# Attention outputs: halves added by transfers, projected in 64-row tiles half a unit later, and V placed head by head

**Profiler page.** How to read it: one execution, slowest core, us unless ns; L and a number is a source line. 1 busy time by engine, 2 the same in 40 slices (tenths; PEclk the granted TensorE clock), 3 DMA queues, 4 the chain that set the end, 5 groups by cost and what they waited for, 6 DMA issues and landing times. The chain is left out here.

```text
span 1476.6 us, 64919 instructions
## 1 busy us (share of the span) xinstructions
PE 1374.9 (93%) x26885; PEld 909.4 (62%) x26885; DVE 1326.9 (90%) x1587; ACT 1034.5 (70%) x1683; POOL 512.7 (35%) x490
## 2 busy tenths in 40 slices
PE   6599999999999999999999999999999999983587
PEld 3256666666666666666666666666666666552465
DVE  8398999999999999999999999999999999995896
ACT  4477777777777777777777777777777777762353
POOL 4312233223322333233222332233222332457686
PEclk8799999999999999999999999999999999996899
DMA  6625555455554444455555554555544444520000
GB/s 198 156 60 130 132 128 125 122 126 128 125 125 120 120 114 115 110 128 135 131 128 133 129 126 122 125 127 126 126 122 124 117 117 95 130 59 1 0 29 29
DMA packets 138884, 165.84 MB, mean 112 GB/s; under 512 B 21696, under 2 KB 100736, under 8 KB 138832
## 3 DMA queue, kind: packets, MB, share of 16 engines
q1 hardware_dynamic: 136848, 160.21, 43.9%
q0 software_dynamic: 1840, 4.52, 1.1%
q10 hardware_dynamic: 144, 0.39, 0.1%
HBM read 9.85 MB, written 4.19 MB: 10 GB/s over the span
## 5 line engine op out<-in xcount | busy, mean ns | idle before, releaser
L726 ACT ACTIVATE weights<-scores,low 128x1024 f32<-128x1024 f32 x512 | 587.3, 1147 | 249.3 <-DVE low L784 245.2
L797 DVE STREAM_TRANSPOSE p_turned<-weights 128x2048 f32<-128x2048 f32 x256 | 589.7, 2303 | 0.0
L905 PE MATMUL s_ps<-k_set,q_set 32*64 32x512 f32 x8192 | 537.6, 600 | 28.1 <-DMA k_set<-stage 14.9
L784 DVE CUSTOM_DVE_ANT_0 scores<-s_ps,strip 128x1024 f32<-128x1024 f32 x384 | 453.4, 1204 | 84.6 <-PE s_ps L905 76.7
L924 PE MATMUL o_ps<-p_turned,v 32*64 32x256 f32 x16384 | 475.6, 375 | 2.9 <-DVE p_turned L797 1.9
L924 PEld LDWEIGHTS o_ps<-p_turned,v 32*64 32x64 f32 x16384 | 416.5, 131 | 92.7 <-issue 57.9
L635 POOL TENSOR_TENSOR y_out<-y_out,row_inv 128x512 f32<-128x512 f32 x128 | 133.1, 1040 | 716.5 <-ACT y_out L711 716.5
L905 PEld LDWEIGHTS s_ps<-k_set,q_set 32*64 32x64 f32 x8192 | 192.3, 132 | 219.6 <-issue 143.7
L772 DVE TENSOR_REDUCE low<-scores 128x1 f32<-128x1024 f32 x128 | 155.9, 1218 | 21.0 <-ACT scores L746 16.5
L638 POOL TENSOR_TENSOR x_sb<-x_sb,y_out 128x512 f32<-128x512 f32 x128 | 165.1, 1290 | 10.1
L864 PEld LDWEIGHTS o_ps<-wout_gated,o_t 128*128 128x128 f32 x1024 | 121.6, 192 | 43.9 <-issue 40.3
(11 more groups left out here) (117 smaller groups left out, 710.3 us busy)
## 6 DMA issues: line engine op xcount, KB each, us to landing
q_set<-stage SPq DMA_DIRECT2D x512, 64.0 KB, 2.1
k_set<-stage SPq DMA_DIRECT2D x512, 64.0 KB, 2.0
v<-v_stage SPq DMA_DIRECT2D x64, 384.0 KB, 4.6
h_unit<-hT SPq DMA_DIRECT2D x32, 512.0 KB, 5.2
v<-v_stage SPq DMA_DIRECT2D x32, 512.0 KB, 3.4
v<-v_stage SPq DMA_DIRECT2D x64, 256.0 KB, 4.6
v<-v_stage SPq DMA_DIRECT2D x64, 128.0 KB, 4.5
x_sb<-x_in SPq DMA_DIRECT2D x4, 512.0 KB, 6.7
```

The lines of the kernel that those rows point to most:

```text
L726: nc.scalar.activation(weights[:, r, :], scores[:, s % SLOTS, :], ACT.Exp, scale=scale, bias=low[:, r:r + 1], accum_out=row_sum[:, s:s + 1 ...
L784: nc.vector.tensor_tensor_reduce(out=scores[:, s % SLOTS, :], in0=s_ps[:, s % SLOTS, :], in1=strip[a][:, first:first + T], scale=-1.0, sca ...
L797: nc.vector.transpose(p_turned[:, run, i % QT:i % QT + 2, :].rearrange("p s k -> p (s k)"), weights[:, i % SCORE_RING:i % SCORE_RING + 2, ...
L905: last = nc.tensor.matmul(s_ps[DH * side:DH * side + DH, t % SLOTS, half * HALF:(half + 1) * HALF], q_set[a][rows, dims, at:at + DH], k_se ...
```

**Starting point.**

| | us |
|---|---|
| time, median of 3 runs (lowest to highest) | 1486.22 (1483.15 to 1488.02) |
| the profiled execution's own time | 1478.42 |
| its span in the profile | 1476.6 |
| TensorE busy, whole span | 1374.9 |
| VectorE busy, whole span | 1326.9 |
| ScalarE busy, whole span | 1034.5 |
| GpSimd busy, whole span | 512.7 |
| window 600 to 1000 us: TensorE, VectorE, ScalarE, GpSimd busy | 399.56, 373.45, 303.58, 118.37 |
| window 1300 to 1400 us: the same | 54.77, 77.54, 38.66, 67.46 |

**Task.**

```python
B, T, D, H, DH = 4, 1024, 128, 16, 64
mod = (silu(c) @ wmod).reshape(B, 6, 1, D)            # sa, ca, ga, sb, cb, gb
ga = (2 * (ga >= 0) - 1) * maximum(abs(ga), 0.25)     # gb likewise
h = layernorm(x) * (1 + ca) + sa
qkv = (h @ w_qkv.T).reshape(B, T, DH, 3, H).transpose(3, 0, 4, 1, 2)
scores = einsum('bhid,bhjd->bhij', q, k) * DH ** -0.5 + rel_bias[j - i + T - 1]
attn = softmax(scores)
out = einsum('bhij,bhjd->bhid', attn, v)              # o, per head
x = x + ga * (out.transpose(0, 2, 1, 3).reshape(B, T, H * DH) @ w_out.T)
h = layernorm(x) * (1 + cb) + sb
x = x + gb * ffn(h)                                   # fp4 linear, silu(gate) * up, fp4 linear
```

**Change tried.**

- ScalarE copies each run's product into one of two `o_t` buffers. A new step on GpSimd, `sum_outputs`, issues two software transfers that accumulate: for the first four query tiles they add the upper 64 partitions to the lower, for the other four the lower to the upper.
- `write_outputs` projects such a run with contractions over 64 rows instead of 128: the two halves of the array take four tiles each, alternating.
- A run's y pieces are written half a unit later, in step 10 and in step 2 of the unit after next. The inverse row sums move from steps 2 and 10 to 6 and 14. From unit 29 (`LN2_UNIT`) on, where the second norm begins, the early places are kept. Unit 1 is unrolled as well.
- The gated output weights are two tiles, one for each head. V is placed head by head: 14 transfers of a unit instead of 7, and the first head's may start before the second head's run of the unit before is through.
- The scratch area for software transfers is set to 8192 bytes.

```diff
@@ -59,14 +59,17 @@
 PV_STEPS = {4: (1, 0, 7), 6: (1, 7, 16), 12: (0, 0, 7), 14: (0, 7, 16)}
-PIECES = ((0, "v", 0, 0, 0), (0, "v", 1, 1, 0), (2, "y", 0, 2, -1), (2, "y", 1, 3, -1),
+
+PIECES = ((0, "v", 0, 0, 0), (0, "v", 1, 1, 0), (2, "y", 2, 2, -2), (2, "y", 3, 3, -2),
           (8, "q", 0, 0, 1), (8, "q", 1, 1, 1), (8, "k", 0, 2, 1),
-          (10, "k", 1, 0, 1), (10, "y", 2, 1, -1), (10, "y", 3, 3, -1))
+          (10, "k", 1, 0, 1), (10, "y", 0, 1, -1), (10, "y", 1, 3, -1))
+EARLY = {(2, "y", 2): ("y", 0, -1), (2, "y", 3): ("y", 1, -1), (10, "y", 0): ("y", 2, -1), (10, "y", 1): ("y", 3, -1)}
 FIRST_PIECES = (("q", 0, 0), ("q", 1, 1), ("k", 0, 2), ("k", 1, 3))
 LAST_PIECES = ((STEPS, "y", 0, 2), (STEPS, "y", 1, 3), (STEPS + 4, "y", 2, 2), (STEPS + 4, "y", 3, 3))
 LAST_PV = STEPS + 2
-INVERT_STEP = {2: 1, 10: 0}
+INVERT_STEP = {6: 1, 14: 0}
+INVERT_EARLY = {2: 1, 10: 0}
 DRAIN = 13
 Y_BUFFERS = 2
...
@@ -93,38 +96,67 @@
 W_COLS = 2 * IC * D + I
-def pieces_at(u, s):
-
-
-    listed = [(t, what, i, bank, u + offset) for t, what, i, bank, offset in PIECES
-              if not isinstance(u, int) or 0 <= u + offset < UNITS]
+def pieces_of(u):
+
+
+    listed = []
+    for t, what, i, bank, offset in PIECES:
+        if isinstance(u, int) and u == LN2_UNIT and (t, what, i) == (10, "y", 0):
+
+            listed += [(10, "y", 2, 1, u - 1), (10, "y", 3, 3, u - 1)]
+        elif isinstance(u, int) and u > LN2_UNIT and (t, what, i) in EARLY:
+            what, i, offset = EARLY[t, what, i]
+            listed.append((t, what, i, bank, u + offset))
+        elif not (isinstance(u, int) and (not 0 <= u + offset < UNITS or u == LN2_UNIT and t == 10 and what == "y")):
+            listed.append((t, what, i, bank, u + offset))
+            if isinstance(u, int) and u == LN2_UNIT and (t, what, i) == (2, "y", 3):
+                listed += [(2, "y", 0, 0, u - 1), (2, "y", 1, 1, u - 1)]
     if isinstance(u, int) and u == UNITS - 1:
         listed += [(t, what, i, bank, u) for t, what, i, bank in LAST_PIECES]
+    return listed
+
+
+def pieces_at(u, s):
+
+
     return [(what, i, bank, n, pieces_before(u) + place + 1)
-            for place, (t, what, i, bank, n) in enumerate(listed) if t == s]
+            for place, (t, what, i, bank, n) in enumerate(pieces_of(u)) if t == s]
 def pieces_before(u):
-    if isinstance(u, int) and u == 0:
-        return len(FIRST_PIECES)
-    none_yet = sum(1 for p in PIECES if p[4] < 0)
-    return len(FIRST_PIECES) - none_yet + len(PIECES) * u
+    if isinstance(u, int):
+        return len(FIRST_PIECES) + sum(len(pieces_of(n)) for n in range(u))
+    return len(PIECES) * u + (pieces_before(2) - len(PIECES) * 2)
+
+
+def outputs_before(u):
+
+
+    if isinstance(u, int):
+        return sum(1 for n in range(u) for p in pieces_of(n) if p[1] == "y")
+    return GROUPS * u + (outputs_before(2) - GROUPS * 2)
+
+
+def outputs_until(u, s):
+
+    return outputs_before(u) + sum(1 for p in pieces_of(u) if p[1] == "y" and p[0] <= s)
 def written(u, what, i):
-    return pieces_before(u) + 1 + [p[1:3] for p in PIECES if p[4] >= 0 or u > 0].index((what, i))
+    return pieces_before(u) + 1 + [p[1:3] for p in pieces_of(u)].index((what, i))
 def units(engine, slot, drain):
-    for s in range(STEPS):
-        slot(0, s)
-    with engine.Fori(1, LN2_UNIT) as u:
+    for u in range(2):
+        for s in range(STEPS):
+            slot(u, s)
+    with engine.Fori(2, LN2_UNIT) as u:
         for s in range(STEPS):
             slot(u, s)
     for u in range(LN2_UNIT, UNITS - 1):
...
@@ -494,7 +526,7 @@
         w_pair = sb["w_pair"]
         h_unit = sbuf("h_unit", [P, T])
         wout_pair = sbuf("wout_pair", [P, 2, D])
-        wout_gated = sbuf("wout_gated", [P, 2 * D])
+        wout_gated = [sbuf(f"wout_gated{a}", [P, D]) for a in range(2)]
         strip = [sbuf(f"strip{a}", [P, STRIP]) for a in range(2)]
         scores = sbuf("scores", [P, SLOTS, T])
         weights = sbuf("weights", [P, SCORE_RING, T])
...
@@ -503,7 +535,7 @@
         row_inv = sbuf("row_inv", [P, 2, QT])
         y_out = sbuf("y_out", [P, Y_BUFFERS, GROUP * D])
         p_turned = sbuf("p_turned", [P, 2, QT, T])
-        o_t = sbuf("o_t", [P, QT, QUADS * QUAD])
+        o_t = [sbuf(f"o_t{a}", [P, QT, QUADS * QUAD]) for a in range(2)]
         stage = sbuf("stage", [P, 2, T])
         v_stage = sbuf("v_stage", [P, 2, QT, DH])
...
@@ -574,18 +607,20 @@
                                                        stage[rows, 1, side * HALF:(side + 1) * HALF]
                                                        ).then_inc(qk_placed[a], 16)
-                def place_v(n):
-                    sync.wait_ge(v_staged, 2 * n + 2)
-                    sync.sem_inc(sync_passed, 1)
+                def place_v(n, a):
+                    if a == 0:
+                        sync.wait_ge(v_staged, 2 * n + 2)
+                        sync.sem_inc(sync_passed, 1)
                     if not (isinstance(n, int) and n == 0):
-                        sync.wait_ge(pv_done, 8 * 2 * n)
+                        sync.wait_ge(pv_done, 8 * (2 * n - 1 + a))
+                        sync.sem_inc(sync_passed, 1)
                     for turn in range(QUADS):
                         edge = QUAD * turn
-                        sync.dma_start(v_set[edge:P, turn, :, :, :],
-                                       v_stage[0:P - edge, :, :, :]).then_inc(v_placed, 16)
+                        sync.dma_start(v_set[edge:P, turn, a, :, :],
+                                       v_stage[0:P - edge, a, :, :]).then_inc(v_placed[a], 16)
                         if turn > 0:
-                            sync.dma_start(v_set[0:edge, turn, :, :, :],
-                                           v_stage[P - edge:P, :, :, :]).then_inc(v_placed, 16)
+                            sync.dma_start(v_set[0:edge, turn, a, :, :],
+                                           v_stage[P - edge:P, a, :, :]).then_inc(v_placed[a], 16)
                 def place(n):
                     if not (isinstance(n, int) and n == 0):
...
@@ -593,7 +628,8 @@
                     sync.dma_start(h_unit[:, :], hT[:, bass.ds((n % B) * T, T)]).then_inc(h_copied, 16)
                     place_qk(n, 0)
                     place_qk(n, 1)
-                    place_v(n)
+                    place_v(n, 0)
+                    place_v(n, 1)
                 place(0)
                 with sync.Fori(1, UNITS) as n:
...
@@ -610,19 +646,17 @@
                                           strip[a][:, CORNER - 1:CORNER].to_broadcast([P, T])
                                           ).then_inc(strip_ready[a], 1)
-                def gate_wout(n):
+                def gate_wout(n, a):
                     hp, b = n // B, n % B
                     if b == 0:
                         if hp > 0:
-                            pool.wait_ge(wout_ready, n)
+                            pool.wait_ge(wout_ready[a], n)
                         for half in range(2):
-                            nc.gpsimd.dma_start(wout_pair[DH * half:DH * half + DH, :, :],
-                                                wout_t[:, 2 * hp:2 * hp + 2, :]).then_inc(wout_loaded, 16)
-                        pool.wait_ge(wout_loaded, 32 * (hp + 1))
-                    for a in range(2):
-                        last = nc.gpsimd.tensor_tensor(wout_gated[:, a * D:(a + 1) * D], wout_pair[:, a, :],
-                                                       gates[:, 0, b, :], ALU.mult)
-                    last.then_inc(wout_ready, 1)
+                            nc.gpsimd.dma_start(wout_pair[DH * half:DH * half + DH, a, :],
+                                                wout_t[:, 2 * hp + a, :]).then_inc(wout_loaded, 16)
+                        pool.wait_ge(wout_loaded, 32 * (2 * hp + a + 1))
+                    nc.gpsimd.tensor_tensor(wout_gated[a][:, :], wout_pair[:, a, :], gates[:, 0, b, :],
+                                            ALU.mult).then_inc(wout_ready[a], 1)
                 def residual(n, j):
                     group = GROUPS * n + j
...
@@ -637,6 +671,16 @@
                     pool.wait_ge(added, group + Y_BUFFERS)
                     nc.gpsimd.tensor_tensor(tiles, tiles, y, ALU.add).then_inc(added, 1)
+                def sum_outputs(run):
+
+                    pool.wait_ge(o_t_done, run + 1)
+                    outputs = o_t[run % 2]
+                    for half in range(2):
+                        own, other = (slice(DH * h, DH * h + DH) for h in (half, 1 - half))
+                        tiles = slice(half * GROUP, half * GROUP + GROUP)
+                        nc.gpsimd.dma_start(outputs[own, tiles, :], outputs[other, tiles, :],
+                                            accum_op=ALU.add).then_inc(o_summed[run % 2], 16)
+
                 def load_weights(hp, parts, loaded, in_place):
                     nc.gpsimd.dma_start(w_pair[:, parts, :],
```

(85 more changed lines are left out.)

**Predicted.** It took TensorE, VectorE and ScalarE to be tied by two score slots, with products waiting for ScalarE's y copies. 10 us won in the steady units less 7 lost in the last gave 1483 us, range 1460 to 1499.

**Outcome.** Run time went up by 1.5%.

The change made the kernel slower: 1509.15 us median of 4 runs (1503.78 to 1516.43), against 1485.72 us (1483.15 to 1488.02) before, ratio 1.0146 with a 95% interval of 1.0093 to 1.0200. The two profiled executions took 1478.42 us before and 1516.43 us after, so the profiles lie 38.0 us apart and the medians 23.4 us; the last point of "Why the prediction was wrong" comes back to this.

The account below looks back on a forecast made before the run.

Parts of the forecast that it names:

- That the time saved on the projections stays off the path: Steady units: products wait for ScalarE's y copies, so of 1.95 us matmul time saved a unit only 0.24 us is won.
- V's part: Steady units: V's transfers starting earlier win perhaps as much again as the 0.24 us a unit.
- That the last four units lose 5 to 10 us: Last units: y waits for two software transfers, 3.3 us each, 7 us exposed after the last; GpSimd may issue late.
- The way to the slower side: Last four units: GpSimd issues sums late, TensorE waits some 4 us twice in each, 1508 us; slower given 0.27.

**Why the prediction was wrong.**

- **That the time saved on the projections stays off the path: right.** The prediction said that each product of weights and values waits for ScalarE's copies of y, so that of some 1.95 us of matmul time a unit only 0.24 us can be won, with as much again from the earlier transfers of V, 7 to 14 us in all. Up to unit 28 the change gained 7.6 us. The traces give 0.11 us a unit to the projections, with their later place, and 0.18 us to V, by a run that changed V's placement alone in the old kernel. The 16 projection instructions of a half unit fell from about 2.0 to 1.16 us, and the product started 0.13 us behind the copies it waits for, where it had started 0.24 us behind them. So the mechanism held, while the projections' part was half the size forecast; V's part, the larger one, had been put down without a row to show it.
- **That the last four units lose 5 to 10 us: this step failed.** It counted two landings of 3.3 us after the last unit and a few us for a late GpSimd. The last seven half units (from the first head's product of unit 28 to the last product) lost 27.6 us, and that is the main cause of the outcome. It is for the most part the transfers: with the last four units projected over all 128 rows, without the transfers and all else as changed, the kernel took 1478.4 us instead of 1509.15, and the last product's copy started at 1333.2 us instead of 1355.4.
- **What the loss is made of.** The transfers are issued by GpSimd, in program order with the work of the second norm. The Trainium skill says in "DMA: Bandwidth & Descriptors", section "SWDGE vs HWDGE vs iDMA", that accumulating during a transfer is open only to transfers issued from GpSimd; the trace agrees as far as it goes, with 21.31 MB in the software queue against 4.52 before. In the last two units and behind them a sum stood in front of the modulation and waited for a product (GpSimd idle for 8.7 us), or stood behind the rounding and went out 5.4 us after its input was ready. Moving the sums in GpSimd's order, and nothing else, brought the last product 14.4 us forward. The 7.8 us left between that kernel and the one without transfers are what order did not mend: mainly the transfers' own time, 4.35 us from the finished copy to the projection (where 0.10 us stood before), and a last product slowed by the lower clock, 8.53 us instead of 7.17.
- **The clock adds to such waits.** In the last unit's stretch the granted clock averaged 0.64 of 2.4 GHz, where it had been 1.00 in the old kernel. After 10.5 us in which TensorE stood idle it was at 0.50, the 1.2 GHz level; over the last product it averaged 0.71, and that product took 9.94 us instead of 7.17. The prediction had no term for it.
- **Catching up the delayed pieces was missed altogether.** Where the delay ends, four y pieces meet in one step. ScalarE waited 2.07 and 1.74 us for one of two buffers, and the half unit took 25.75 us instead of 19.44. With four buffers, in the kernel without transfers in the last units, it took 20.07. This is 6.3 of the 27.6 us.
- **The way to the slower side.** The prediction named GpSimd issuing late, TensorE waiting 4 us twice in each of the last four units, 1508 us, as its strongest rival. The time is nearly that, in part by luck. The mechanism is half that: GpSimd was late, but the waits are few and long (4.6 and 10.5 us of TensorE's), one of them is VectorE's for the norm (4.95 us), and the crowded step isn't among them.
- **What stays open.** Behind the last product the profiled execution of the changed kernel took 159.1 us and that of the old one 141.2, though the matmul work of this part is the same. The 17.9 us lie in the feed-forward loop, which has two paces: from its first to its last exponent step it took 89.5 us in the old kernel's trace and 107.4 us in the new one's, but 90.0 us with the last units' transfers left out and 88.7 us with GpSimd's order moved, and 106.1 us with the half unit's delay undone. The four runs of the changed kernel lie in two pairs, at 1504 and 1515 us, and 25 later runs of the old kernel from 1480 to 1488 and from 1494 to 1504. That the pairs are the two paces is likely and not shown, and so is any hold that the change has on the pace. The 20.0 us lost by the last product account for most of the 23.4 us between the medians without it, and the lower pair of the changed kernel alone stands 18.1 us above the old kernel's median beside it (1503.8 against 1485.72).

**What to carry to other kernels.**

A wait is moved, not removed, when the work is handed to another engine's queue: before a transfer is put on an engine, list what stands in front of it and behind it in that engine's program order at the busiest place, which here was the last four units and not the long steady part. A saving on the engine that looks always busy is worth what lies between it and the next wait; read that gap (0.24 us a unit here) and not the busy time of the instructions (3.9 us a unit). And a pipeline that delays a piece must catch it up somewhere; check the buffers at that step.

**What the runs showed of the hardware that I had not expected.**

The feed-forward loop runs in one of two phases. VectorE's scaling of 256 columns takes 0.42 us when it starts before GpSimd's rounding (here 0.28 us before), as in the old kernel's timeline:

```profile
1422.98 0.42 DVE L1318 TENSOR_TENSOR hid_q<-hid,hid_scale 128x256 f32 x1
1423.26 1.69 POOL L1215 TENSOR_TENSOR hid<-hid,hid_mag  x1 [0.27 <-ACT hid_mag L1279]
```

and 1.84 us where GpSimd began 0.1 us before it, as in the changed kernel's:

```profile
1433.10 1.67 POOL L1283 TENSOR_TENSOR hid<-hid,hid_mag  x1 [1.71 <-ACT hid_mag L1347]
1433.20 1.84 DVE L1386 TENSOR_TENSOR hid_q<-hid,hid_scale 128x256 f32 x1
1434.95 1.68 POOL L1286 TENSOR_TENSOR hid<-hid,hid_mag  x1 [0.18 <-POOL hid L1283]
```

In the second case VectorE's ends 0.27 us after GpSimd's (1435.04 and 1434.77). The mean over the loop rose from 0.55 us (1400 to 1460 us, before) to 1.48 us (1424 to 1484 us, after). The Trainium skill describes this in "SBUF — State Buffer", section "Who interferes with whom": VectorE's second read port is GpSimd's, so that a VectorE instruction with two inputs in SBUF contends with a GpSimd instruction that reads SBUF, and that the shared ports are an exclusive lock for which the order of issue decides who is blocked. The rows agree roughly: VectorE's own 0.42 us and the 1.57 that were left of GpSimd's 1.67 make 1.99, and 1.84 were measured. That this one instruction makes the slower pace is not shown: another VectorE step of the loop, the exponent step on 704 columns, goes the other way, with a median of 0.95 us in the old kernel and 0.53 in the changed one.

And a change in the places of the pieces, with the same number of TensorE, VectorE and GpSimd instructions, went with 240 packets in the instruction queue instead of 42, which kept coming in the steady units, and with TensorE idle for 4.2 to 4.6 us at the head of the units from 600 to 1000 us. That this is the loop fetching its instructions anew is the likely reading; no run separates it.
